# Identity products on TensorE in the gaps of a mix's opening and ahead of the band's first scores

### What is the reference?

```python
def reference(x, ...):
    x = x + attn_a(layernorm(x), Wq, Wk, Wv, Wo)     # 16 heads of 16, causal, then @ Wo.T
    x = x + ffn(layernorm(x), W_r, W_k, W_v, mu_r, mu_k)
    x = x + attn_b(layernorm(x), Wq, bq, Wk, bk, Wv, bv)   # banded softmax attention
    x = x + ffn(layernorm(x), W_r, W_k, W_v, mu_r, mu_k)
    return x

def ffn(x, W_r, W_k, W_v, mu_r, mu_k):
    x_prev = concatenate([zeros, x[:, :-1]], axis=1)
    xr = mu_r * x + (1 - mu_r) * x_prev
    xk = mu_k * x + (1 - mu_k) * x_prev
    return sigmoid(xr @ W_r.T) * (square(relu(xk @ W_k.T)) @ W_v.T)
```

### What does the change do?

A new function issues `n` float32 products of the identity with itself (128 columns each) into a PSUM bank that nobody reads before it is written anew; no semaphore is tied to them. It is called at the end of full attention (12 products), in the opening of the first mix (3, 5, 3 and 8 products) and before the band's first scores (20 products): 51 in all.

```diff
+def keep_busy(pe, bank, ident, n):
+
+    for _ in range(n):
+        pe.matmul(bank[0:P, 0:P], ident[:], ident[:], start=True, stop=True)
...
@@ project_and_attend_full, tensor @@
                 for use in uses[cuts[1] if at < len(UNITS) else 0:]:
                     use_ring(use)
+            keep_busy(pe, pS_banks[0], ident, 12)
...
@@ mix_attend_band_and_mix, tensor @@
                     for use in uses:
                         use_ring(use)
+                    keep_busy(pe, pO, ident, 20)
                     uses, early = [], []
                 if g < G:
                     if j == 0:
                         pe.wait_ge(max_loaded, 48 * (g + 1))
                     scores(at, g, j)
...
@@ mix, tensor @@
+        unused = pR.rearrange("p n a c -> p (n a c)")
         for c in range(2):
             turn_heads(c)
+            if wo_sb is not None:
+                keep_busy(pe, unused, ident, 3)
             project_heads(c)
+            if wo_sb is not None and c == 0:
+                keep_busy(pe, unused, ident, 5)
         transpose(0)
         for c in range(NC):
             cols = size(chunks[c])
             if c + 2 < NC:
                 turn_heads(c + 2)
+            if wo_sb is not None and c == 0:
+                keep_busy(pe, unused, ident, 8)
             pe.wait_ge(blend_done, 2 * c + 1)
```

### What did one profiled run look like?

How to read it: one execution, slowest core, us unless ns; L and a number is a source line. 1 busy time by engine, 2 the same in 40 slices (tenths; PEclk the granted TensorE clock), 3 DMA queues, 4 the chain that set the end, 5 groups by cost and what they waited for, 6 DMA issues and landing times. The chain is left out here.

```text
span 646.9 us, 11990 instructions; the slowest of 8 cores (640.2 to 646.9 us)
## 1 busy us (share of the span) xinstructions
PE 559.2 (86%) x4507; PEld 346.4 (54%) x4507; DVE 440.9 (68%) x1308; ACT 299.5 (46%) x543; POOL 186.3 (29%) x282
## 2 busy tenths in 40 slices
PE   1599859999999999999999998879896499889694
PEld 0367524455555555555555554556663366657563
DVE  3567779889999778787566751274568698952750
ACT  1234405565656666666676666133341134445331
POOL 2566611111141411312211676233473000000241
PEclk9989958999999999999999999599998599998697
DMA  3459959606029554000000000000045600000001
GB/s 100 124 140 173 82 38 78 130 3 130 2 59 210 129 140 118 3 1 2 2 2 3 2 3 1 1 0 1 11 121 142 178 3 3 4 4 1 1 18 57
DMA packets 42594, 35.91 MB, mean 56 GB/s; under 512 B 15028, under 2 KB 40440, under 8 KB 42536
## 3 DMA queue, kind: packets, MB, share of 16 engines
q1 hardware_dynamic: 39227, 33.30, 26.6%
q10 hardware_dynamic: 1773, 1.67, 0.9%
q0 software_dynamic: 1536, 0.17, 0.2%
HBM read 19.13 MB, written 5.43 MB: 38 GB/s over the span
## 5 line engine op out<-in xcount | busy, mean ns | idle before, releaser
L1023 DVE TENSOR_REDUCE full_maxes<-full_pM 116x1 f32<-116x444 f32 (+12 forms) x421 | 221.5, 567 | 55.1 <-PE full_pM L897 29.9
L1012 ACT ACTIVATE full_probs<-full_pS 116x696 f32<-116x696 f32 (+4 forms) x320 | 185.2, 628 | 121.8 <-PE full_pS L940 100.4
L894 PE MATMUL full_pM<-full_k_local,full_q_local 117*116 117x401 bf16 (+10 forms) x352 | 118.3, 347 | 3.0 <-DMA full_q_local<-q_parts 1.5
L956 PE MATMUL full_pO<-full_probs,v_far 116*32 116x348 f32 (+4 forms) x1280 | 107.5, 407 | 0.1
L940 PE MATMUL full_pS<-full_q_local,full_k_local 120*116 120x348 bf16 (+4 forms) x512 | 104.8, 282 | 3.0 <-ACT full_probs L1012 2.4
L894 PEld LDWEIGHTS full_pM<-full_k_local,full_q_local 117*116 117x116 bf16 x352 | 43.8, 129 | 64.1 <-DVE full_maxes L1023 52.4
L940 PEld LDWEIGHTS full_pS<-full_q_local,full_k_local 120*116 120x116 bf16 (+1 forms) x512 | 58.5, 131 | 21.5 <-ACT full_probs L1012 11.0
L1375 ACT ACTIVATE band_probs<-band_pS 128x1024 f32<-128x1024 f32 (+2 forms) x40 | 37.7, 942 | 49.8 <-PE band_pS L1311 49.6
L1386 DVE CUSTOM_DVE_ANT_0 band_pM<-band_pM,mask_q 128x256 f32<-128x256 f32 (+1 forms) x138 | 52.6, 436 | 9.5 <-issue 8.6
L1310 PE MATMUL band_pS<-mask_k,identb 128*128 128x256 bf16 (+2 forms) x160 | 37.2, 275 | 6.7 <-DMA band_q_op<-band_max_parts 6.7
L956 PEld LDWEIGHTS full_pO<-full_probs,v_far 116*32 116x32 f32 (+1 forms) x1280 | 25.3, 108 | 32.1 <-issue 26.6
(11 more groups left out here) (215 smaller groups left out, 894.6 us busy)
## 6 DMA issues: line engine op xcount, KB each, us to landing
full_k_local<-k_parts SPq DMA_DIRECT2D x24, 200.5 KB
full_q_local<-q_parts SPq DMA_DIRECT2D x48, 72.5 KB
band_k_op<-band_parts_apart SPq DMA_DIRECT2D x18, 116.0 KB, 2.3
band_q_op<-proj_b_parts SPq DMA_DIRECT2D x12, 116.0 KB, 2.4
band_q_op<-band_parts_apart SPq DMA_DIRECT2D x12, 116.0 KB, 2.3
k_extra<-proj_a_parts SPq DMA_DIRECT2D x12, 111.0 KB, 6.6
full_k_local<-const_k_fixed SPq DMA_DIRECT2D x4, 300.8 KB
x_mid<-in_L_attn_a_x SPq DMA_DIRECT2D x1, 1160.0 KB
```

The source lines that it names most:

```text
L894: mm = pe.matmul(bank[0:QW, 0:p.width], queries(s, h, p.tile * QW, QW, rows), keys(h, p.key, p.width, rows), start=True, stop=not p.diagonal)
L956: mm = pe.matmul(pO[VW * h:VW * (h + 1), unit.lo:unit.width], v_sb[0:rows, unit.tile, g * HG + h], probs[0:rows, u % 2, h, unit.lo:unit.wi ...
L1012: act.activation(probs[0:rows, u % 2, 2 * pair:2 * pair + 2, unit.lo:unit.width], pS[0:rows, pair, :, unit.lo:unit.width], ACT.Exp).then_i ...
L1023: dve.reduce_max(maxes[:, p.turn, row, p.part:p.part + 1], bank[0:QW, 0:p.width], AX.X).then_inc(ring_read, 1)
```

### How fast was the old version?

| what | value |
| --- | --- |
| median of 3 runs | 646.11 us (643.56 to 690.59) |
| profiled execution, its own time | 648.75 us |
| profiled execution, span of its slowest core (core 1) | 646.9 us |
| spans of the 8 cores | 640.2 to 646.9 us |
| mean granted TensorE clock of the cores | 0.934 to 0.947 |
| TensorE busy, share of the span | 559.2 us, 86% |
| VectorE busy, share of the span | 440.9 us, 68% |
| granted clock, 403 to 404 us, then 404 to 405 us | 1.00, 0.86 |
| granted clock, 410 to 415 us, 415 to 420 us, 420 to 435 us | 0.50, 0.66, 1.00 |
| granted clock, 497 to 515 us, 515 to 520 us, 520 to 580 us | 0.50, 0.76, 1.00 |

### Faster or slower?

The edit saved 0.75% of the run time.

| what | before | after |
| --- | --- | --- |
| median, 14 runs each | 647.14 us | 642.56 us |
| ratio (95% interval) | | 0.9925 (0.9902 to 0.9948) |
| profiled execution, span of its slowest core | 646.9 us (core 1) | 638.4 us (core 5) |
| spans of the 8 cores | 640.2 to 646.9 us | 636.2 to 638.4 us |
| TensorE busy, instructions | 559.2 us, 4507 | 565.8 us, 4609 |

The ratio stands for 4.9 us less (647.14 x 0.0075; 3.4 to 6.3 by the interval). In some executions the cores of one die ran at a lower clock and took longer: the ratio leaves these out, while the medians and the upper ends of ranges in this document include them.

A forecast was written before the change was run, and what follows sets the result against it. It took TensorE's chain of waits in the mix's opening, at 1.2 GHz, as the path: 646.1 - 5.2 (opening) + 0.2 (added products) = 641.1 us, 640.8 if the later dip is missed too; range 637.5 to 645.0 us.

The forecast's parts named there:

- The sizes in the opening: Mix's opening: at full clock its transposes and Wo products save 5.6 us, counted as 5.2 because copies keep their length.
- The price of an added product: Per 128-column product: about 0.14 us at full clock, 0.25 at half; cost in the mix's gaps 0 to 0.3 us.
- The 20 products ahead of the band's first scores: Before the band's scores: scores about 1.7 us late, clock rises one to three us earlier; net counted as nothing.
- The later fall: Later in the mix, dip at 435 to 439 us: if the moved schedule misses it, 640.8 instead of 641.1 us.
- The way to slower: Mix and band: clock falls anyway, products at 0.25 us overhang their gaps, no earlier rise in the band; 648.7 us.

### Why was the prediction right?

**The main cause.** The kernel gains 4.9 us (ratio 0.9925) because TensorE runs the first mix's opening at 2.4 instead of 1.2 GHz. Before, it idled 2.7 us between full attention and the mix, and the granted clock was only 0.50 to 0.66 over the next 5 us on every core; with the change it is 1.00 on every core through the first 20 us of the mix. The stretch from the mix's first product to the next projection's first transpose fell from 53.2 to 49.1 us on average. The 12 products ahead of the mix alone bring it to 49.3 us, the 19 inside it alone to 50.8, the band's 20 alone leave it at 52.5. So the gains of the 12 and of the 19 overlap, and the 12 make most of it. The mix's 4.1 us, less the 0.24 that it starts later, are 3.9 us; the ratio's interval (3.4 to 6.3 us) holds that as well as 4.9, and the rest is not assigned.

**The sizes in the opening.** I forecast 5.3 us less. The main term was the opening: I priced its products by the same forms at full clock and counted 5.2 us. The Wo products went from 3.76 and 6.02 us to 1.98 and 3.71, the transposes from 1.00 and 1.81 to 0.59 and 0.96: 5.35 us together. From the slowest core before to the slowest after, the whole mix stretch lost 5.03 us (54.96 to 49.93). This step held, but for one kind of core only. Two cores had stayed at half clock for 13.7 us. The other six had it for 3.4 us (four) or 6.8 us (two) and once more for about 3 us behind the 1.56 us wait after the opening, and their mix was 52.4 to 52.8 us. Rows of such a core of the kernel before (core 0), where the 16 instructions of the second Wo group already ran at full clock:

```profile
407.08 3.39 PE L1727 MATMUL mix_a_pA<-L_attn_a_Wo_sb,mix_a_oT 128*116 128x256 f32 x8 [0.51 <-ACT mix_a_oT L1672]
412.96 3.71 PE L1727 MATMUL mix_a_pA<-L_attn_a_Wo_sb,mix_a_oT 128*116 128x256 f32 x16 [0.70 <-ACT mix_a_oT L1672]
420.02 3.32 PE L1761 MATMUL mix_a_pV<-mix_a_xk,L_ffn_W_k_sb 128*128 128x232 f32 x8 [1.56 <-DVE mix_a_xk L1627]
```

From the mix's first product to the group behind its next wait, of about 2 us, the two cores took 30.0 and 30.1 us and the six 27.5 to 27.8; with the change all eight take 24.9. So the opening gave 5.1 us on two cores, 2.5 to 2.9 on six and 3.3 on average. I had read one core only. The whole sum came near in part by luck: those two cores were also the slowest of the profiled execution, and the smaller gain on the others was partly made up by the later fall below, which I had priced too low. The Trainium skill, TensorE: Matmul & The Clock Gate, section "Part 1: The HAM clock gate", says that the throttled state is the default and that activity releases the throttle; the trace agrees, as extra products without any use kept the granted clock at 1.00 where it had been 0.50.

**The price of an added product.** Here the prediction missed. It took 0.14 us at full clock from eight float32 transposes in 1.01 us. The trace has two instructions for each added product and one for each transpose: 12 products stand as 24 instructions of 2.84 us, 0.24 us each. The profile before held the right price in its Wo products, which are also two instructions each: 16 instructions in 3.62 us are eight products of 256 columns, 0.45 us each or 0.23 us for 128 columns. So the 12 fill all but 0.3 us of the idle time instead of 1.7 us of it, and the mix starts 2.98 instead of 2.74 us after the last sums. Inside the mix the price is small: where the clock never falls, the mix takes 48.20 us with the 12 and the 19 products and 48.08 with the 12 alone. The Trainium skill, FP8 and Floating Point Precision, section "TensorE Precision Notes", says that true float32 takes four passes through the array. An estimate from that, for 128 columns at 2.4 GHz, is 0.21 us; the 0.24 us measured agrees with it, and the prediction's 0.14 does not.

**The 20 products ahead of the band's first scores.** I expected the scores 1.7 us late, the clock's rise one to three us earlier, and a net of between 1 us lost and 1 us won. Both sizes were off, and the errors cancel. The scores came 1.7 to 3.3 us late: 20 products ran 5.45 to 7.06 us in a gap of 3.3. But the clock rose 3.0 to 6.4 us after the ring products started instead of 9.6 to 10.5, so it was at 1.00 when the scores started, and VectorE took its next maximum 1.79 instead of 3.21 us behind them. With these products alone the band took 110.5 us on seven cores, on six of the kernel before 110.55; with the whole change but without them it took 110.6 us, with them 111.0. The net held within its range, at zero or a small loss: on the two cores where the clock rose latest, the band took 111.8 us.

**The later fall.** I allowed for a little less time if the moved schedule missed the fall behind the later wait of 1.96 us in the mix, and put 0.3 us on it. It is worth more, 1.7 us: with the change the mix is 48.2 us without it and 49.9 with it. Rows of the changed kernel, core 5 and then core 1, show the same products behind the same wait at either clock:

```profile
429.52 5.05 PE L1776 MATMUL mix_a_pV<-mix_a_xk,L_ffn_W_k_sb 128*128 128x464 f32 x8 [1.96 <-DVE mix_a_prod L1647]
429.78 3.35 PE L1776 MATMUL mix_a_pV<-mix_a_xk,L_ffn_W_k_sb 128*128 128x464 f32 x8 [1.96 <-DVE mix_a_prod L1647]
```

Every core had this fall before; after the change, four of eight did, which makes 0.85 of the mix's 4.1 us. In the runs on record 14 of 16 cores have it where the mix is left as it was, and 16 of 32 where products were added in or ahead of it. What decides it on a single core is left open.

**The way to slower** asked that the clock fall all the same. It did not in the first 10 us of the mix on any core with the 12 products in place; with the 19 inside the mix alone it did, and even then the mix was shorter than before, 50.8 against 53.2 us.

**The 8.5 us between the two profiled spans** are only in part the change's. From the slowest core before to the slowest after, 5.0 us of them lie in the mix, 0.9 ahead of any added product and 2.8 in the band, less 0.2 by which the mix starts later. The slowest core before waited 2.69 us, another of the same execution 1.34, for the store of the last head group's maxima, and on the first the clock fell behind that wait. Rows of the kernel before, the slow core first, then core 0:

```profile
582.04 0.23 PE L1310 MATMUL band_pS<-mask_k,identb 128*128 128x128 bf16 x1 [2.69 <-DMA band_q_op<-band_max_parts]
```

```profile
579.04 0.23 PE L1310 MATMUL band_pS<-mask_k,identb 128*128 128x128 bf16 x1 [1.34 <-DMA band_q_op<-band_max_parts]
```

With the 12 products alone seven of eight cores had such a long band (112.4 to 113.2 us), with the 19 inside the mix alone four (112.1 to 112.7 us), with the whole change none. The wait alone does not make it: with the 12 products alone the eighth core waited 2.19 us, kept its clock and had a band of 110.6 us. What makes that store slow on some cores and runs is left open.

### What carries over to other kernels?

Look at the granted clock beside each wait of TensorE, on every core: a dependent chain of products at half clock behind an idle stretch takes up to twice as long (3.76 us for 1.98 here), and filling that stretch with useless products is cheap where the engine waits anyway (here about 0.2 us for 4 us). Put the products into the wait that precedes the chain, price them from a record of the same kind (a float32 product is two instructions, a transpose one), and end them before the wait does: 20 products of 0.24 to 0.5 us in a gap of 3.3 us gave back all that the clock brought. In a kernel of 8 cores judge such a change by stage lengths on all cores, since the slowest core's span also holds chance falls of the clock of 2 to 3 us.

### What did the runs show of the hardware that was not expected?

- The clock fell behind short waits: 2.7 us ahead of the mix (from 2.1 us before the end of that wait on one core to 1.05 us after it on another), about 2 us inside it (every core before, half of them after), and 1.56 us on six of eight cores before and on three of eight with the 12 products alone, while five cores of that run kept it over the same gap. One core lost it behind 0.90 us in the band. The same gap thus costs or does not cost from core to core.
- After the same idle stretch, the low clock lasted 3.4 us on four cores, 6.8 on two and 13.7 on the two slowest. The Trainium skill, TensorE: Matmul & The Clock Gate, section "Part 1: The HAM clock gate", calls the number of slow products at a kernel's start run-variable; here the length of the low clock varies between the cores of one execution, in the middle of a kernel. With 19 extra products in the opening every core was back at 0.89 or more in the second 5 us.
- An added float32 product of 128x128 by 128 columns took 0.24 us at full clock and 0.5 us at half clock (3 products in 1.50 us), in two instructions.
